# Eight graphs through four graph layers: neighbour rows gathered in the order of the nodes' neighbour counts, with lists and maxima scattered through DRAM

**Profiler page.** One profiled execution on the slowest core, in us unless ns is written; L12 is line 12 of the kernel. 1 busy time (PEld: TensorE's weight loads), 2 busy tenths in 40 slices (PEclk: granted clock), 3 DMA queues, 4 the chain that ended last, 5 costly groups with the idle time before them and its releaser, 6 DMA issues.

```text
span 2072.4 us, 18268 instructions
## 1 busy us (share of the span) xinstructions
PE 983.7 (47%) x5254; PEld 648.4 (31%) x5254; DVE 1622.5 (78%) x2542; ACT 676.0 (33%) x1118; POOL 1455.8 (70%) x1437
## 2 busy tenths in 40 slices
PE   0000053546535554364545465274555555375576
PEld 0000031433325232352325232252425232353363
DVE  8636797879969689888978789898888799774563
ACT  2001043333324333342433334242433343241443
POOL 5777777777778777777778777777777777774000
PEclk9999987777767768686777778687677787586888
DMA  4355533464253633444343643434333533334000
GB/s 146 83 62 97 110 82 49 61 94 122 72 60 47 108 111 71 58 88 98 103 58 53 96 125 71 60 78 114 104 57 52 98 114 71 49 56 60 0 1 11
DMA packets 92723, 157.96 MB, mean 76 GB/s; under 512 B 25334, under 2 KB 59132, under 8 KB 92604
## 3 DMA queue, kind: packets, MB, share of 16 engines
q0 software_dynamic: 47936, 104.95, 32.1%
q1 hardware_dynamic: 44668, 51.66, 7.6%
HBM read 147.33 MB, written 9.18 MB: 76 GB/s over the span
## 4 chain that ended last, share of the span: by engine, by line
POOL 55%; issue 23%; DVE 11%; PE 6%; DMA 3%; ACT 2%; POOLq 1%; DVEq 0%; ACTq 0%
POOL gath L322 54%; DMA gath<-blank 3%; DVE top L606 3%; DVE key L608 2%; PE psA L908 1%; DVE agg L631 1%; PE psB L986 1%; PE psA L950 1%; DVE score L660 1%; DVE key L595 1%; DVE hcT L716 1%; PE psB L877 0%; POOL gath L351 0%; ACT score L454 0%; DVE stats L569 0%
## 5 line engine op out<-in xcount | busy, mean ns | idle before, releaser
L322 POOL DMA_INDIRECT gath<-h_rows,idx x1392 | 1433.1, 1030 | 440.1 <-issue 422.9
L631 DVE TENSOR_REDUCE agg<-gath 128x128 f32<-128x3200 f32 x64 | 356.4, 5574 | 262.9 <-DMA gath<-h_rows,idx 137.7
L606 DVE MAX8 top<-key 128x8 f16<-128x1024 f16 x256 | 307.9, 1219 | 6.1 <-DVE key L595 2.0
L383 ACT ACTIVATE prob<-score,negmax 128x1024 f32<-128x1024 f32 x128 | 147.0, 1149 | 346.8 <-DVE negmax L660 223.6
L608 DVE MATCH_REPLACE8 key<-top,key 128x1024 f16<-128x1024 f16 x192 | 231.3, 1207 | 0.0
L986 PE MATMUL psB<-prob,gz 128*128 128x512 f32 x256 | 140.1, 680 | 164.9 <-ACT gz L393 164.9
L877 PE MATMUL psB<-ident,hn 128*128 128x128 f32 x192 | 52.2, 428 | 270.2 <-ACT hn L422 253.0
L908 PE MATMUL psA<-mask,score 128*128 128x512 bf16 x768 | 169.4, 379 | 1.6 <-ACT score L454 1.6
L422 ACT ACTIVATE hn<-xs,shift,root 128x128 f32<-128x128 f32 x168 | 66.9, 480 | 235.1 <-DVE shift L582 235.1
L950 PE MATMUL psA<-gn,probT 128*128 128x128 f32 x1024 | 135.0, 290 | 0.0
L950 PEld LDWEIGHTS psA<-gn,probT 128*128 128x128 f32 x1024 | 129.4, 206 | 0.8
(11 more groups left out here) (126 smaller groups left out, 1758.5 us busy)
## 6 DMA issues: line engine op xcount, KB each, us to landing
raw<-in_adj_dram SPq DMA_DIRECT2D x64, 512.0 KB, 5.0
gath<-h_rows,idx POOLq DMA_INDIRECT x1392
h<-in_x_dram SPq DMA_DIRECT2D x8, 512.0 KB, 5.3
h_rows<-h SPq DMA_DIRECT2D x8, 512.0 KB, 3.9
xs<-in_x_dram SPq DMA_DIRECT2D x8, 512.0 KB, 4.5
gath<-blank POOLq DMA_DIRECT2D x8, 512.0 KB
out_dram<-xs SPq DMA_DIRECT2D x8, 512.0 KB, 3.2
gath<-blank POOLq DMA_DIRECT2D x6, 640.0 KB
```

What stands on the lines that cost most here:

```text
L322: nc.gpsimd.indirect_dma_start(out=gath[:, t % GSLOTS, s * C:(s + 1) * C], out_offset=None, in_=h0_rows[q][:, :], in_offset=bass.IndirectO ...
L383: nc.scalar.activation(prob[:, t % 2, :], score[:, t % 2, :], ACT.Exp, bias=negmax[:, t:t + 1], scale=-1.0, accum_out=total[:, t:t + 1]).t ...
L606: last_pass[t] = step(V.max(top[:, t, eight], keys))
L631: V.tensor_reduce(out=agg[:, t, :], in_=gath[:, slot, :].rearrange("p (s c) -> p c s", c=C), axis=AX_X, op=ALU.max).then_inc(reduced, 1)
```

**Starting point.**

| | kernel before |
|---|---|
| median of 3 runs | 2077.16 us |
| the profiled execution | 2074.24 us, span 2072.4 us |
| VectorE (DVE) busy | 1622.5 us, 78% |
| GpSimd (POOL) busy | 1455.8 us, 70% |
| TensorE (PE) busy | 983.7 us, 47% |
| ScalarE (ACT) busy | 676.0 us, 33% |
| gathers | 1392 of 128 rows |
| software DMA queue | 47936 packets, 104.95 MB, 32.1% of 16 engines' span |
| all DMA | 157.96 MB, mean 76 GB/s |
| chain that ended last | POOL 55%, issue 23%, DVE 11%, PE 6%, DMA 3%, ACT 2% |

**Reference program.**

```python
def _L0_gnn_ref(A, X, W, b):                     # A [8,1024,1024] int32, X [8,1024,128]
    mask = A != 0
    scores = jnp.where(mask, -jnp.arange(N, dtype=jnp.float32), neg_inf)
    vals, idx = jax.lax.top_k(scores, 25)
    valid = vals > neg_inf
    feats = jax.vmap(lambda x, i: x[i])(X, idx)
    feats = jnp.where(valid[..., None], feats, neg_inf)
    agg = feats.max(axis=2)
    degree = mask.sum(axis=-1)
    agg = jnp.where((degree <= 25)[..., None], jnp.maximum(agg, 0.0), agg)
    return jax.nn.relu(jnp.concatenate([X, agg], axis=-1) @ W + b)

h = jnp.maximum(_layernorm(x), 0.0); x = x + _L0_gnn_ref(adj, h, W0, b0)
h = jnp.maximum(_layernorm(x), 0.0); x = x + gat_softmax_over_rows(h, adj)
h = jnp.maximum(_layernorm(x), 0.0); x = x + gat_softmax_over_columns(h, adj)
h = jnp.maximum(_layernorm(x), 0.0); x = x + two_graph_convs_with_elu(h, adj)
```

**Patch.** All 1024 nodes of a graph are put in the order of their neighbour counts, falling. Per graph, VectorE marks for every node the counts that it reaches (`atleast`) and the one that it has (`exactly`), TensorE sums these into each node's place in the order, and GpSimd scatters the index lists (25 indices and the node's own number) into a DRAM table at these places by 8 indirect DMAs; the table is read back as `order`. The tiles are now tiles of that order and gather 25, 25, 18, 14, 12, 11, 9 and 8 slots, 122 in all, into one ring of 68 slots. Where a node of a tile has more neighbours than the tile's slots, GpSimd fetches the rest one by one and takes the maximum itself. The maxima go back to the nodes' own places by 8 more indirect DMAs into DRAM and are read back into `hn`. The pairs of slots, their counting and the blank block are gone.

The place in the order needs all eight selections of a graph, so VectorE now selects two graphs ahead (tiles 0 to 2 of a graph three ahead, in the convolution), and still reduces one ahead. The adjacency is loaded twice, once for the keys and once for `kinds`, which has one buffer instead of two; ScalarE copies all eight tiles of `kinds` for graph g + 1 in the convolution of graph g, the last two behind the last ELU. At the start, VectorE selects all of graph 0, then graph 1 and three tiles of graph 2, before the layers of graph 0.

```diff
@@ -17,9 +17,14 @@
 SLOPE = 0.2
 BIG = 9e15
 SAMPLES = 25
-GSLOTS = 3
-ALWAYS = 13
-PAIRS = (SAMPLES - ALWAYS) // 2
+SLOTS = (25, 25, 18, 14, 12, 11, 9, 8)
+FIRST = (0, 25, 50, 0, 25, 50, 14, 37)
+FREED = (-1, 0, -2, 1, 2, 3, 1, 2)
+GROWS = 68
+KINDS = SAMPLES + 1
...
-blank = nc.dram_tensor("blank", [P, 2 * PAIRS * C], F32, kind="Internal").ap()
+lists = nc.dram_tensor("lists", [N, KINDS], U32, kind="Internal").ap()
+agg_rows = nc.dram_tensor("agg_rows", [N, C], F32, kind="Internal").ap()
...
 xs = [sb(f"xs{q}", [P, T, C], F32) for q in range(2)]
-kinds = [sb(f"kinds{q}", [P, T, N], BF16) for q in range(2)]
+kinds = sb("kinds", [P, T, N], BF16)
...
 h0 = [sb(f"h0_{q}", [P, T, C], F32) for q in range(2)]
-agg = sb("agg", [P, T, C], F32)
...
+exactly = sb("exactly", [P, T, KINDS], BF16)
...
+position = [sb(f"position{q}", [P, T], U32) for q in range(2)]
+gath = sb("gath", [P, GROWS * C], F32)
+spare = sb("spare", [P, C], F32)
+larger = sb("larger", [P, C], F32)
...
 mask = sb("mask", [P, T, N], BF16)
...
+        sp.dma_start(kraw[:, t % 3, :], adj_v[g, t]).then_inc(kraw_in[t % 3], 16)
+    def load_lists(g, q):
+        sp.wait_ge(listed, 16 * T * (g + 1))
+        sp.sem_inc(sp_turn, 1)
+        sp.dma_start(order[q][:, :, :], lists.rearrange("(t p) s -> p t s", p=P)).then_inc(lists_in, 16)
+    def load_agg(g, first=False):
+        if not first:
+            sp.wait_ge(hnT_ps, 6 * g)
+            sp.sem_inc(sp_turn, 1)
+            sp.wait_ge(rest_ready, 8 * g - 6)
+            sp.sem_inc(sp_turn, 1)
+        sp.wait_ge(agg_scattered, 16 * T * (g + 1))
+        sp.sem_inc(sp_turn, 1)
+        sp.dma_start(hn[:, :, :], agg_rows.rearrange("(t p) c -> p t c", p=P)).then_inc(agg_in, 16)
...
+    def scatter_lists(g, q):
+        pool.wait_ge(position_ready, g + 1)
+        pool.sem_inc(pool_turn, 1)
+        for t in range(T):
+            nc.gpsimd.indirect_dma_start(
+                out=lists[:, :], out_offset=bass.IndirectOffsetOnAxis(ap=position[q][:, t:t + 1], axis=0),
+                in_=idx[q][:, t, :], in_offset=None,
+            ).then_inc(listed, 16)
+    def scatter_best(g, q, t):
+        pool.wait_ge(reduced, 8 * g + t + 1)
+        pool.sem_inc(pool_turn, 1)
         nc.gpsimd.indirect_dma_start(
-            out=gath[:, t % GSLOTS, s * C:(s + 1) * C], out_offset=None, in_=h0_rows[q][:, :],
-            in_offset=bass.IndirectOffsetOnAxis(ap=idx[:, t, s:s + 1], axis=0),
-        ).then_inc(gathered[t % GSLOTS], 16)
-    def gather(g, q, first=False):
+            out=agg_rows[:, :], out_offset=bass.IndirectOffsetOnAxis(ap=order[q][:, t, SAMPLES:KINDS], axis=0),
+            in_=best[:, t, :], in_offset=None,
+        ).then_inc(agg_scattered, 16)
+    def gather_tile(g, q, t, first):
+        slots = SLOTS[t]
+        if t < 6 and not (first and t < 3):
+            pool.wait_ge(reduced, 8 * g + FREED[t])
+        pool.sem_inc(pool_turn, 1)
+        for s in range(slots):
+            row = FIRST[t] + s
+            gather_slot(q, t, s, gath[:, row * C:(row + 1) * C]).then_inc(gathered[t], 16)
+        if slots == SAMPLES:
+            return
+        beyond = pool.value_load(order[q][0:1, t, slots:slots + 1], min_val=0, max_val=N)
+        with pool.If(beyond < N):
+            head = gath[:, FIRST[t] * C:(FIRST[t] + 1) * C]
+            pool.wait_ge(gathered[t], 16 * slots * (g + 1))
+            pool.sem_inc(pool_turn, 1)
+            steps = {"n": 0}
+            def link(ins):
+                steps["n"] += 1
+                ins.then_inc(spare_used, 1)
+                pool.wait_ge(spare_used, steps["n"])
+                pool.sem_inc(pool_turn, 1)
+            for s in range(slots, SAMPLES):
+                gather_slot(q, t, s, spare[:, :]).then_inc(spare_in, 16)
+                pool.reg_add(spare_count, spare_count, 16)
+                pool.wait_ge(spare_in, spare_count)
+                pool.sem_inc(pool_turn, 1)
+                link(nc.gpsimd.tensor_tensor(larger[:, :], head, spare[:, :], ALU.subtract))
+                link(nc.gpsimd.tensor_scalar(larger[:, :], larger[:, :], 0.0, None, ALU.is_gt))
+                link(nc.gpsimd.tensor_tensor(head, head, larger[:, :], ALU.mult))
...
+        pool.sem_inc(rest_done, 1)
...
         pool.wait_ge(h0_stored, 16 * g + 16)
-        for t in range(T):
-            pool.wait_ge(idx_ready, 8 * g + t + 1)
...
-                with pool.If(pairs > k):
-                    gather_slot(q, t, ALWAYS + 2 * k)
-                    gather_slot(q, t, ALWAYS + 2 * k + 1)
...
-                                        blank[:, 0:2 * (PAIRS - k) * C]).then_inc(done, 32 * (PAIRS - k))
+        pool.sem_inc(pool_turn, 1)
+        pool.wait_ge(lists_in, 16 * g + 16)
+        for t in range(T):
+            gather_tile(g, q, t, first)
+            if 3 <= t < T - 1:
+                scatter_best(g, q, t - 3)
+        if not last:
+            scatter_lists(g + 1, 1 - q)
+        for t in range(4, T):
+            scatter_best(g, q, t)
+    scatter_lists(0, 0)
     gather(0, 0, first=True)
     with pool.Fori(0, (B - 2) // 2) as pair:
         gather(pair * 2 + 1, 1)
...
-    def copy_kinds(g, q, t):
-        act.wait_ge(adj_in[t % 2], 16 * (4 * g + t // 2 + 1))
-        nc.scalar.copy(kinds[q][:, t, :], raw[:, t % 2, :]).then_inc(kinds_sb, 1)
+    def copy_kinds(g, t):
+        act.wait_ge(kraw_in[t % 3], 16 * ((3, 3, 2)[t % 3] * g + t // 3 + 1))
...
         for n in passes:
...
-        link(V.tensor_reduce(out=pairs_sum[:, rows], in_=occupied[:, rows, :], axis=AX_X, op=ALU.add))
-        V.tensor_copy(wanted[:, rows], pairs_sum[:, rows]).then_inc(wanted_ready, 1)
+                select_pass(g, q, t, n)
+    def classes(g):
+        link(V.tensor_scalar(atleast[:, :, 1:KINDS], top[:, :, 0:SAMPLES], 0.0, None, ALU.is_gt))
+        V.tensor_tensor(exactly[:, :, :], atleast[:, :, 0:KINDS], atleast[:, :, 1:KINDS + 1], ALU.subtract).then_inc(counted, 1)
+    def place(g, q):
+        dve.wait_ge(rank_ps, g + 1)
+        link(V.tensor_tensor(places[:, :, :], counts, exactly[:, :, :], ALU.mult))
+        link(V.tensor_reduce(out=placed[:, :], in_=places[:, :, :], axis=AX_X, op=ALU.add))
+        V.tensor_copy(position[q][:, :], placed[:, :]).then_inc(position_ready, 1)
     def reduce(g, t):
-        slot = t % GSLOTS
-        dve.wait_ge(gathered[slot], 16 * SAMPLES * ((3, 3, 2)[slot] * g + t // GSLOTS + 1))
-        V.tensor_reduce(out=agg[:, t, :], in_=gath[:, slot, :].rearrange("p (s c) -> p c s", c=C),
+        rows = gath[:, FIRST[t] * C:(FIRST[t] + SLOTS[t]) * C]
+        dve.wait_ge(gathered[t], 16 * SLOTS[t] * (g + 1))
+        if SLOTS[t] < SAMPLES:
+            dve.sem_inc(dve_turn, 1)
+            dve.wait_ge(rest_done, 6 * g + t - 1)
+        V.tensor_reduce(out=best[:, t, :], in_=rows.rearrange("p (s c) -> p c s", c=C),
                         axis=AX_X, op=ALU.max).then_inc(reduced, 1)
...
+        o = 1 - q
         restart_links()
-        V.tensor_scalar(flat(mask[:, :, :]), flat(kinds[q][:, :, :]), 0.0, BIG, ALU.is_le, ALU.mult).then_inc(mask_ready, 1)
-        if ahead == 0:
-            reduce(g, 7)
-        if ahead >= 1:
...
         dve.wait_ge(scores_sb, 2 * g + 2)
-        attention(g, 1, ahead >= 1, 7)
+        attention(g, q, 1, left >= 2, 7)
         dve.wait_ge(score_ready, 16 * g + 16)
-        V.tensor_scalar(flat(mask[:, :, :]), flat(kinds[q][:, :, :]), 1.0, None, ALU.is_equal).then_inc(mask_ready, 1)
-        if ahead >= 1:
+        V.tensor_scalar(flat(mask[:, :, :]), flat(kinds[:, :, :]), 1.0, None, ALU.is_equal).then_inc(mask_ready, 1)
+        if left >= 2:
+            classes(g + 2)
+        if left >= 1:
...
         link(V.tensor_scalar(degree[:, :], psD[:, T:2 * T], 1.0, None, ALU.max))
         V.reciprocal(rdegree[:, :], degree[:, :]).then_inc(rdegree_ready, 1)
-        if ahead >= 2:
-            select(g + 2, (0,), range(0, 4))
+        if left >= 1:
+            reduce(g + 1, 5)
         split(g, 0)
-        if ahead >= 2:
-            select(g + 2, (0,), range(4, PASSES))
-        if ahead >= 1:
-            reduce(g + 1, 5)
+        if left >= 1:
+            reduce(g + 1, 6)
+            reduce(g + 1, 7)
+        if left >= 3:
+            select(g + 3, o, (0,), range(0, 4))
         divide(g, 0)
-        if ahead >= 1:
-            reduce(g + 1, 6)
+        if left >= 3:
+            select(g + 3, o, (0,), range(4, PASSES))
         elu(g, 0)
-        if ahead >= 2:
-            select(g + 2, (1, 2), range(0, 3))
+        if left >= 3:
+            select(g + 3, o, (1, 2), range(0, 3))
         split(g, 1)
-        if ahead >= 2:
-            select(g + 2, (1, 2), range(3, PASSES))
+        if left >= 3:
+            select(g + 3, o, (1, 2), range(3, PASSES))
         divide(g, 1)
-        if ahead >= 2:
-            reduce(g + 1, 7)
         elu(g, 1)
...
     for t in range(2, T):
-        select(0, (t,))
+        select(0, 0, (t,))
+    dve.wait_ge(consts_ready, 4)
+    classes(0)
+    place(0, 0)
+    head(1, 1)
```

(205 more changed lines are left out.)

147 lines of the change are left out of this document (63 added, 84 removed).

**Estimate beforehand.** GpSimd's gathers were taken as the bound before, VectorE after, at about 200 us a graph. Start 320 + 6 x 198 + 185 + 167 = 1860 us, put at 1850 for early selections; range 1780 to 1940 us.

**Effect.** New time over old: 0.9004, so faster.

The changed kernel takes 1870.73 us (median of 4 runs, 1869.31 to 1871.17) against 2077.97 us before: a ratio of 0.9004, 95% interval 0.8988 to 0.902, 207 us less. Its profiled execution has a span of 1867.3 us.

What follows compares the result with a forecast made beforehand.

Steps and rivals of the forecast that it cites:

- GpSimd's transfers as the bound before: Kernel before, GpSimd: 174 gathers a graph at 1.35 us make 234 us, matching the 235.3 us between graphs.
- 181 us of VectorE's work: Changed kernel, each graph: VectorE's 195 us busy, less 17 for shorter maxima, plus about 3 for the ranking.
- 18 us of waits: Changed kernel, on top of VectorE's work: TensorE's and ScalarE's answers, the maxima's reload, late kinds; about 200 us a graph.
- 3 us were added for the ranking: VectorE's work per graph after the change: ranking the nodes was put at about 3 us.
- 320 us in front of the layers: Start: selections near 100 us, ranking, scatter and reload 25, 130 gathers and scatters 175, last maxima and return 20.
- 198 for the first graph: The sum's term for each of six graphs after the start, 6 x 198 us.
- 185 us for the last graph but one: Near the end: this graph has maxima but no selection, so about 185 us.
- 167 for the last: End: the last graph takes 2072 - 1905 = 167 us, as before.
- 10 were taken off: Whole run: VectorE does some selections of later graphs in the long start, so 1860 us became 1850.
- The strongest way to slower: GpSimd fetches up to 17 extra rows singly, some 80 us a tile; three such tiles in each graph bring 2150 us or more.
- GpSimd's load after the change: GpSimd, each graph: 122 gathers and 16 scatters, 138 x 1.35 = 186 us, below VectorE's bound.

**Why the prediction was right.**

The forecast was 1850 us in a range of 1780 to 1940, with GpSimd's transfers as the bound before and VectorE's work, at about 200 us a graph, as the bound after. Measured were 1870.73 us, and that exchange of bounds. Its split of the first 518 us was wrong, and its sum came right partly by luck.

**The main cause: the number of gathers.** Each indirect transfer takes about 1.03 us on GpSimd and 0.30 us pass before the next. With all gaps counted it is 1.35 us, and the kernel before had 174 gathers a graph: 234 us, and its graphs were 235.3 us apart. With the gathers alone cut to 122 a graph, and the small fills from the blank block gone with them, the kernel before took 1866.96 us instead of 2075.85, as much as the change as a whole gained (207 us). Put back to 174 gathers, the changed kernel took 2385.51 us.

**What else is in the 207 us.** With the gathers and the maxima both cut to 122 slots, without order, lists and scatters, the kernel before took 1780.12 us. So, in this sequence, the gathers gave 209 us and the shorter maxima, on top of them, 87; the order, the lists, the scatters and the longer look-ahead took 91 back.

**VectorE's work, rightly not taken for the old bound.** With only the maxima shortened, to the same 122 slots, the kernel before took 2070.45 us, 5 us less, though the maxima took 135 us less. The busiest engine by its share was VectorE, 78% against GpSimd's 70%; the 440 us of gaps between gathers were not on that count, and with them GpSimd was taken for 90% of the span. The Trainium skill, "Perfetto Trace Analysis", section "Identifying the Most-Contended Engine", says to optimise the engine of the highest occupancy first. Here that would have been VectorE, and the measurement decides against it: 135 us of its work were worth 5 us until the gathers were cut, and 87 us afterwards.

**The bound after, and its waits.** The prediction said 181 us of VectorE's work and 18 us of waits, about 200 us a graph. Measured: 183 us of work and 19 us of waits, 202 us, and graphs between 202 and 206 us where nothing of the start or end plays in. With half the gathers, 63 a graph, the changed kernel's middle graph still took 202.5 us. The 181 us came out of two slips that nearly cancel: VectorE's 195 us before were read from a stretch that is not one graph (from one first mask to the next it was 200.5 us), and 3 us were added for the ranking, where 200.5 less 17 for the maxima already gives the measured 183. Nor is VectorE's work the whole of the new bound: when the kernel before, with its gathers cut, lost 17 us of it a graph, a graph got 10 us shorter, and the rest came back as waits for TensorE and ScalarE.

**The first graph, and the start.** The forecast put 320 us in front of the layers and 198 for the first graph, 518 us together. The layers began with the first graph's mask at 281.9 us, the maxima were back for the first layer at 301.7 us, and the second graph's mask stood at 515.1 us. The split was off by 38 us one way and 35 the other, and the sum held by luck: the first graph took 233 us, 26 of them waiting for gathers, and the forecast had no term for these waits. Graph 1's gathers could start only at 295 us, behind those of graph 0, which had waited for the order of its 1024 nodes; with half the gathers the first graph took 204.5 us. The first steps of the start came as forecast: eight selections until 94 us (100 were put), the ranking done at 97.6, the scatters until 109, the first gather at 114 us; the maxima's reload was issued at 297 us.

**The end.** The prediction had 185 us for the last graph but one and 167 for the last; they took 180.5 and 167.6. The forecast's terms summed to 1860 us, and 10 were taken off for selections done early, in the start. Measured were 1871: four middle graphs took 3.5 to 8 us more than 198, and the selections done early show in the third graph from the end, 190 us.

**The strongest way to slower did not happen.** It priced, at 2150 us or more, rows fetched one by one for nodes with more neighbours than their tile's slots. The trace has 976 gathers, 8 x 122, so this never ran; its price stays unmeasured.

**What was sized too low.** GpSimd's load after the change, 122 gathers and 16 scatters, was put at 186 us. Its real pace is 197 us: with each maximum of the changed kernel reading half its slots, VectorE had 171 us of work, a middle graph took 197 us and GpSimd all but never waited for another engine after the start. 139 transfers were busy 151 us there, 1.08 us each instead of 1.03, and between two graphs it stands 4.6 us, at the place where the program waits for the reloaded lists. This did not move the forecast, since the 202 us of VectorE's work and waits lie above, but by only 5 us. The change brought the two engines almost level, and neither alone has much left to give: half the gathers made a middle graph no shorter, half the maxima 5 us.

**Where the 91 us went.** Nearly all of what the changed kernel takes over the 1780.12 us of the kernel before with both cuts is the start: the layers begin at 197.7 us there and at 281.9 in the changed kernel. The seven distances between graphs sum to 1413 and 1418 us: the changed kernel's first is 28 us longer, its last two 11 and 8 us shorter, as its selections lie further ahead. The order costs next to nothing in the middle (202 to 206 against 204 to 206 us), and 84 us before the first layer, by two causes that overlap. The first gather waits for eight selections and the order instead of one selection, and starts at 113.9 us instead of 27.6:

```profile
113.88 0.99 POOL L389 DMA_INDIRECT gath<-h_rows,order  x1 [4.56 <-DMA order<-lists]
```

```profile
27.61 1.11 POOL L323 DMA_INDIRECT gath<-h_rows,idx  x1 [16.32 <-DVE idx L588]
```

And VectorE selects 19 tiles in front of the layers instead of 11, 231 us of work there instead of 150. With half the gathers the changed kernel's layers still began at 248.8 us, with VectorE busy for 234 of them. So fewer gathers gave back 33 of the 84 us, and what then stands in front of the layers is VectorE's own work; no run takes the eight extra selections out. What they save at the other end is little: the 19 us by which the last two distances are shorter. The kernel with both cuts leaves neighbours out; the order is what makes 122 slots enough.

**What to carry to other kernels.**

An engine's pace is its instructions times the distance between their starts, not its busy share: compare that product with the distance between the repeats of the stage, and the engine where both agree is the bound. A change that cuts it is worth what is left to the next engine (here 235 to 202 us a graph, not to 186), so read the next engine's busy time and add the waits that the first had hidden. A sort in front of a pipeline is paid at the fill: look for what used to start after one tile and now needs all, and for the work that a longer look-ahead moves in front of the first stage.

**What the runs showed of the hardware.**

An indirect transfer of 128 rows costs GpSimd nearly the same time whatever the bytes of a row: a scatter of 128 lists of 104 bytes took 1.04 us, one of 128 rows of 512 bytes 1.07 us, a gather 1.06 us, each with 0.30 us before the next. No run here changes the number of rows. A gather's data landed a median of 2.6 us after issue, so the span on GpSimd's row is not the transfer. The Trainium skill, "Perfetto Trace Analysis", section "DMA Instruction — SWDGE (GPSIMD)", says the same of that span, that it ends when the descriptors have been made and not when the data has moved; the trace agrees with its 1.06 against 2.6 us.

The second reading of the adjacency and the reloads of lists and maxima raised the hardware queue from 7.6% of a 2072 us span to 14.9% of a 1867 us one (the scatters go by the software queue, which fell from 32.1% to 14.9%). No wait for it appeared among VectorE's longest; a middle graph had its DMA engines busy 34%.
